# Score products of a cross-attention kernel on 64-row halves of TensorE

### What is the reference?

```python
def attention(target, source, mask, Wq, bq, Wk, bk, Wv, bv):   # target = layernorm(x)
    q = einsum('oc,bct->bot', Wq, target) + bq                 # k, v alike, from source
    dot = einsum('bhdt,bhds->bhts', q, k) / sqrt(8)
    m = mask_t * mask_s
    dot = m * dot - (1.0 - m) * 1e6
    amap = softmax(dot, axis=-1) * m
    return einsum('bhts,bhds->bhdt', amap, v)

def ffn(x, w_gate, w_up, w_down):      # mx_linear: both operands quantized in blocks of 32
    return mx_linear(silu(mx_linear(x, w_gate)) * mx_linear(x, w_up), w_down)

x = x + attention(layernorm(x), ctx, mask, ...)
x = x + ffn(layernorm(x), w_gate, w_up, w_down)
```

### What was edited?

Each product of `qk1` and `qk2` takes only the 64 partitions of its head, from `qs` and from `ks`. The zero blocks of `qs` and the eight memsets that wrote them are left out. `qk2` has four products of 256 columns in a unit where it had two of 512; a bank of it now holds the two neighbouring heads (i2) of one half (e), and no longer the two halves of one i2, and the exponential and `values` follow that. In `qk1` the number and the order of the products, which alternate between the halves, stay; in `qk2` both products of half 0 come first, then both of half 1.

```diff
@@ -102,7 +102,7 @@
         qk_f = sb("qk_f", [C, 2, 2, PC])
         qk_r = sb("qk_r", [C, 2, 2, PC])
         qk_p = sb("qk_p", [C, 2, 2, 3, PC], BF16)
-        qs = sb("qs", [128, QR, H2, 2, T], BF16)
+        qs = sb("qs", [128, QR, H2, T], BF16)
         ks = [sb(f"ks{g}", [128, H2, (b1 - b0) * T], BF16) for g, (b0, b1) in enumerate(GROUPS)]
         sg = sb("sg", [128, 2, 512])
         v_s = sb("v_s", [128, B * TH, HEADS, HD + 1])
@@ -181,7 +181,7 @@
         ld_x = [sem(f"ld_x{p}") for p in range(PAIRS)]
         ld_c = [sem(f"ld_c{p}") for p in range(PAIRS)]
         ld_wf = [sem(f"ld_wf{i}") for i in range(3)]
-        pool = sem("pool"); ones_set = sem("ones_set"); ring_zero = sem("ring_zero");
+        pool = sem("pool"); ones_set = sem("ones_set");
         idents = sem("idents"); halves = sem("halves"); v_ones = sem("v_ones")
         fill_zero = sem("fill_zero"); o_zero = sem("o_zero"); smc_done = sem("smc_done")
         wt_done = sem("wt_done"); wt_copied = sem("wt_copied"); mt_done = sem("mt_done")
@@ -283,9 +283,9 @@
             bank = o_bank[0] if b + X_LAG < STEPS else o_bank[1]
             return bank[:, 256:256 + T // 2].bitcast(BF16)
 
-        def s_room(b, n, i2):
-
-            return r_bank[1][:, i2, :] if b >= B - LAG and n % 2 == 1 else s_bank[i2][:, :]
+        def s_room(b, n, e):
+
+            return r_bank[1][:, e, :] if b >= B - LAG and n % 2 == 1 else s_bank[e][:, :]
 
         def blocks(ap):
             return ap.rearrange("p (n k) -> p n k", k=MXB)
@@ -354,7 +354,7 @@
                 sp.wait_ge(q_wr[b // 2], 64)
                 half = slice(T * (b % 2), T * (b % 2 + 1))
                 for e in range(2):
-                    sp.dma_start(qs[ROWS * e:ROWS * (e + 1), b % QR, :, e, :],
+                    sp.dma_start(qs[ROWS * e:ROWS * (e + 1), b % QR, :, :],
                                  q_rows_d[b // 2][:, :, H2 * e:H2 * (e + 1), half].rearrange("j d g t -> (j d) g t")
                                  ).then_inc(q_rd[b % QR], 16)
 
@@ -421,7 +421,7 @@
                 sp.wait_ge(shift_wr, 16 * (b + 1))
                 for e in range(2):
                     row = ROWS * e + SHIFT_ROW
-                    sp.dma_start(qs[row:row + 3, b % QR, :, e, :], shift_d[b, e]
+                    sp.dma_start(qs[row:row + 3, b % QR, :, :], shift_d[b, e]
                                  ).then_inc(shift_rd[b % 2], 16)
 
             def att_write(b):
@@ -509,12 +509,6 @@
             rstd_of(0, 2, 2)
             gp.dma_start(bv_row[:, :], bv.rearrange("(a c) -> a c", a=1)).then_inc(ld_bv, 16)
             gp.memset(v_s[:, :, :, HD:HD + 1], 1.0).then_inc(v_ones, 1)
-            def zero_ring(i):
-
-                for e in range(2):
-                    gp.memset(qs[ROWS * e:ROWS * (e + 1), i, :, 1 - e, :], 0.0).then_inc(ring_zero, 1)
-                    gp.wait_ge(ring_zero, 2 * i + e + 1)
-
 
             def remainder(p, i, n):
                 gp.wait_ge(hi_done, n)
@@ -531,14 +525,7 @@
             gp.affine_select(out=ident_b[:, :], in_=ident_b[:, :], compare_op=ALU.not_equal, fill=1.0,
                              base=0, pattern=[[-1, 128]], channel_multiplier=1).then_inc(idents, 1)
             rstd_of(2, 4, 4)
-            gp.wait_ge(v_ones, 1)
-            gp.wait_ge(idents, 2)
-            gp.wait_ge(rstd_done, 2)
-            zero_ring(0)
             rstd_of(4, B, 5)
-            gp.wait_ge(rstd_done, 3)
-            for i in range(1, QR):
-                zero_ring(i)
 
             for p in range(2, PAIRS):
                 for i in range(2):
@@ -781,13 +768,13 @@
                 b = k - LAG
                 for n in range(UNITS):
                     if 0 <= b < B:
-                        for i2 in range(2):
-                            u = 2 * (UNITS * b + n) + i2
+                        for e in range(2):
+                            u = 2 * (UNITS * b + n) + e
                             act.wait_ge(qk2_done, u + 1)
                             if u >= PR:
 
                                 act.wait_ge(pv_done, (u - PR) // 2 + 1)
-                            act.activation(probs[:, u % PR, :, :], s_room(b, n, i2).rearrange("p (e t) -> p e t", t=T),
+                            act.activation(probs[:, u % PR, :, :], s_room(b, n, e).rearrange("p (i t) -> p i t", t=T),
                                            ACT.Exp, scale=1.0 / SQRT_HD).then_inc(exp_done, 1)
                     if n == 0 and batch(k - 1, X_LAG) is not None:
                         copy_x_rows(batch(k - 1, X_LAG))
@@ -1236,16 +1223,16 @@
                     pe.wait_ge(k_rd[g], 32)
                 if n == 0:
                     pe.wait_ge(q_rd[b % QR], 32 * (b // QR + 1))
-                    pe.wait_ge(ring_zero, 2 * min(b + 1, QR))
                 if m == 0:
                     pe.wait_ge(smc_done, 1)
                 if m >= 2:
                     pe.wait_ge(max_done, m - 1)
                 for i2 in range(2):
                     for e in range(2):
+                        rows = slice(ROWS * e, ROWS * (e + 1))
                         last = pe.matmul(r_bank[m % 2][:, e, S * i2:S * (i2 + 1)],
-                                         qs[:, b % QR, 2 * h4 + i2, e, 128 * th:128 * th + 128],
-                                         ks[g][:, 2 * h4 + i2, cols_of(b)], start=True, stop=True)
+                                         qs[rows, b % QR, 2 * h4 + i2, 128 * th:128 * th + 128],
+                                         ks[g][rows, 2 * h4 + i2, cols_of(b)], start=True, stop=True)
                 last.then_inc(qk1_done, 1)
 
             def qk2(b, n):
@@ -1261,13 +1248,16 @@
                 if b == B - LAG and n == 1:
 
                     pe.wait_ge(max_done, UNITS * B)
-                for i2 in range(2):
+                for e in range(2):
                     if u >= 1:
 
-                        pe.wait_ge(exp_done, 2 * (u - before) + i2 + 1)
-                    pe.matmul(s_room(b, n, i2), ks[g][:, 2 * h4 + i2, cols_of(b, 128, 128 * sh)],
-                              qs[:, b % QR, 2 * h4 + i2, :, :].rearrange("p e t -> p (e t)"),
-                              start=True, stop=True).then_inc(qk2_done, 1)
+                        pe.wait_ge(exp_done, 2 * (u - before) + e + 1)
+                    rows = slice(ROWS * e, ROWS * (e + 1))
+                    for i2 in range(2):
+                        last = pe.matmul(s_room(b, n, e)[:, T * i2:T * (i2 + 1)],
+                                         ks[g][rows, 2 * h4 + i2, cols_of(b, 128, 128 * sh)],
+                                         qs[rows, b % QR, 2 * h4 + i2, :], start=True, stop=True)
+                    last.then_inc(qk2_done, 1)
 
             def values(b, n):
 
@@ -1291,7 +1281,7 @@
                 for j in range(4):
                     e, i2 = j % 2, j // 2
                     last = pe.matmul(o_bank[g // 2][32 * j:32 * j + HD + 1, T * (g % 2):T * (g % 2 + 1)],
-                                     v_s[:, TH * b + sh, H2 * e + 2 * g + i2, :], probs[:, (2 * u + i2) % PR, e, :],
+                                     v_s[:, TH * b + sh, H2 * e + 2 * g + i2, :], probs[:, (2 * u + e) % PR, i2, :],
                                      start=(sh == 0), stop=(sh == 1))
                 last.then_inc(pv_done, 1)
 
```

### What does the profiler show before the change?

One profiled execution on the slowest core, in us unless ns is written; L12 is line 12 of the kernel. 1 busy time (PEld: TensorE's weight loads), 2 busy tenths in 40 slices (PEclk: granted clock), 3 DMA queues, 4 the chain that ended last, 5 costly groups with the idle time before them and its releaser, 6 DMA issues.

```text
span 244.7 us, 3913 instructions
## 1 busy us (share of the span) xinstructions
PE 178.8 (73%) x1268; PEld 83.1 (34%) x1268; DVE 197.6 (81%) x372; ACT 126.4 (52%) x245; POOL 149.2 (61%) x165
## 2 busy tenths in 40 slices
PE   2356549898899961899599899948796459567564
PEld 1114325556343320243243343312222115335353
DVE  5779148799999942999989989999855999799840
ACT  3332200235776750577578778765788315444422
POOL 4356960076277531867686544889973677977850
PEclk9999999999999995699999999997999877988979
DMA  5997999994849994160160612121022100000001
GB/s 148 301 303 181 218 279 268 206 337 159 266 91 329 218 270 101 31 130 23 37 122 24 120 30 47 31 48 33 25 52 48 27 24 0 23 21 24 21 21 64
DMA packets 32491, 28.77 MB, mean 118 GB/s; under 512 B 5760, under 2 KB 31384, under 8 KB 32088
## 3 DMA queue, kind: packets, MB, share of 16 engines
q1 hardware_dynamic: 32296, 28.26, 44.5%
q0 software_dynamic: 176, 0.28, 0.4%
HBM read 19.55 MB, written 11.08 MB: 125 GB/s over the span
## 4 chain that ended last, share of the span: by engine, by line
DVE 24%; PE 23%; DMA 22%; issue 14%; POOL 9%; ACT 3%; SPq 3%; POOLq 0%; ACTq 0%; DVEq 0%
DVE negmax L936 10%; PE o_bank L1293 6%; DMA att_d<-o_sb 6%; POOL qk_p L624 5%; PE r_bank L1246 5%; DMA den_c<-att_d 4%; PE s_bank L1268 4%; DMA ks<-k_rows_d 3%; DMA fill_d<-wf 2%; DMA bias<-in_L_xattn_bq 2%; POOL cs L614 2%; DMA shift_d<-shift_t 2%; ACT probs L790 2%; DMA k_rows_d<-fill_d 2%; DVE shift_p L956 2%
## 5 line engine op out<-in xcount | busy, mean ns | idle before, releaser
L936 DVE TENSOR_REDUCE negmax<-r_bank 128x4 f32<-128x1024 f32 x64 | 77.4, 1214 | 9.6 <-PE r_bank L1246 9.6
L790 ACT ACTIVATE probs<-s_bank 128x512 f32<-128x512 f32 x112 | 60.9, 598 | 31.1 <-PE s_bank L1268 30.9
L1246 PE MATMUL r_bank<-ks,qs 128*128 128x256 bf16 x256 | 42.1, 292 | 12.0 <-issue 10.6
L1293 PE MATMUL o_bank<-probs,v_s 128*9 128x256 f32 x512 | 40.4, 388 | 4.7 <-ACT probs L790 3.3
L1268 PE MATMUL s_bank<-qs,ks 128*128 128x512 bf16 x112 | 35.7, 394 | 3.8 <-DMA qs<-shift_d 3.1
L1246 PEld LDWEIGHTS r_bank<-ks,qs 128*128 128x128 bf16 x256 | 21.8, 102 | 31.7 <-issue 21.4
L1342 PE MATMUL r_bank<-qk_f,x_qt 128*128 128x512 bf16 x64 | 18.4, 429 | 13.2 <-DVE xn L1063 11.9
L555 POOL TENSOR_TENSOR qk_r<-wf,w_am 128x512 f32<-128x512 f32 x12 | 13.4, 1119 | 22.6 <-DVE w_am L996 22.6
L561 POOL TENSOR_TENSOR qk_r<-qk_r 128x512 f32<-128x512 f32 x12 | 15.4, 1281 | 7.9 <-DVE qk_r L1056 7.9
L1293 PEld LDWEIGHTS o_bank<-probs,v_s 128*9 128x9 f32 x512 | 7.8, 88 | 32.2 <-issue 18.9
L745 ACT ACTIVATE sg<-r_bank 128x512 f32<-128x512 f32 x16 | 9.6, 597 | 16.1 <-PE r_bank L1342 15.9
(11 more groups left out here) (121 smaller groups left out, 336.9 us busy)
## 6 DMA issues: line engine op xcount, KB each, us to landing
qs<-q_rows_d SPq DMA_DIRECT2D x16, 256.0 KB, 5.5
ks<-k_rows_d SPq DMA_DIRECT2D x4, 512.0 KB, 6.5
ks<-k_rows_d SPq DMA_DIRECT2D x2, 1024.0 KB, 10.1
k_rows_d<-qk_p SPq DMA_DIRECT2D x4, 384.0 KB, 4.0
q_rows_d<-qk_p SPq DMA_DIRECT2D x4, 384.0 KB, 3.7
att_d<-o_sb SPq DMA_DIRECT2D x32, 36.0 KB
cs<-in_ctx SPq DMA_DIRECT2D x4, 256.0 KB, 6.1
xs<-in_x SPq DMA_DIRECT2D x4, 256.0 KB, 6.0
```

The lines of the kernel that those rows point to most:

```text
L790: act.activation(probs[:, u % PR, :, :], s_room(b, n, i2).rearrange("p (e t) -> p e t", t=T), ACT.Exp, scale=1.0 / SQRT_HD).then_inc(exp_d ...
L936: ve.tensor_reduce(negmax[:, b % 2, th, :, 2 * g:2 * g + 2], r_bank[m % 2][:, :, :].rearrange("p e (i s) -> p e i s", s=S), op=ALU.max, ax ...
L1246: last = pe.matmul(r_bank[m % 2][:, e, S * i2:S * (i2 + 1)], qs[:, b % QR, 2 * h4 + i2, e, 128 * th:128 * th + 128], ks[g][:, 2 * h4 + i2, ...
L1293: last = pe.matmul(o_bank[g // 2][32 * j:32 * j + HD + 1, T * (g % 2):T * (g % 2 + 1)], v_s[:, TH * b + sh, H2 * e + 2 * g + i2, :], probs ...
```

### What were the times without the change?

| | |
|---|---|
| time, median of 3 runs | 245.81 us (245.66 to 247.41) |
| profiled execution, span | 244.7 us |
| TensorE busy | 178.8 us (73%) |
| VectorE busy | 197.6 us (81%) |
| ScalarE busy | 126.4 us (52%) |
| GpSimd busy | 149.2 us (61%) |
| `qk1` products, L1246 | 256 of 128x256, 42.1 us |
| `qk2` products, L1268 | 112 of 128x512 into `s_bank`, 35.7 us |
| row maxima, L936 | 64, 77.4 us |

### What did the forecast say?

Less TensorE work was taken to count only where TensorE sets the pace, with VectorE pacing 147.6 to 157 us. The terms 0.3 + 0.8 + 0.9 = 2.0 us less gave 243.8 us, range 241.0 to 247.0.

### What happened to the run time?

Change in run time: +1.7%.

The changed kernel takes 249.78 us (median of 4 runs, 246.35 to 251.52) where the kernel before took 246.32 us (4 runs, 245.66 to 247.41): the ratio is 1.017, with a 95% interval of 1.009 to 1.025. It is slower; whether by 2% or more the interval leaves open. Executions of one and the same kernel spread by up to 3.4% here; the ratios leave the longest ones out, the medians are of all.

What follows compares the result with a forecast made beforehand.

Steps and rivals of the forecast that it cites:

- the halves run side by side: Score products on the two row halves overlap: four products take about 0.3 us, the transposed ones about 0.35, a unit 1.2.
- My slower case: Halves don't overlap: 0.11 us more in some 40 units of transposed scores, giving 250 us; slower by over 1% had chance 0.15.
- the loop belongs to VectorE: Between 147.6 and 157 us VectorE is busy throughout, so shorter score products save only 0.3 us in all in the loop.
- the memsets were free: The memsets, 14.4 us on GpSimd in the first 35 us, are off the chain; dropping them saves nothing.
- the gain between 62.8 and 80 us: TensorE paces this stretch; a unit falls from 1.52 to 1.2 us, so about 0.8 us may reach the att_d write's landing.
- the rest of the loop: 0.3 us saved at VectorE's few pauses in the loop, and 0.9 us over 16 units from 166 to 185 us.

### Why was the prediction wrong?

**The main cause.** TensorE's clock fell to 1.2 GHz in most of 44 to 71 us (mean 0.62 instead of 1.00). There the float32 projections and the score products then set the pace, which VectorE and transfers had set before: the first exponentials began 3.4 us late (66.64 us instead of 63.27), the first write of the attention output 3.4 us late, the span was 3.3 us longer. The profiled executions of all ten kernels agree: where the mean clock of this stretch was 0.75 or less, the first write was issued at 82.3 us or later and the span was 247.4 us or longer; where it was 0.81 or more, 79.9 us at the latest, and 244.7 us at most. "Row scores" are the products whose maxima VectorE takes, "transposed scores" those for the exponential.

| kernel | clock, 44 to 71 us | first write, us | span, us | runs of 249 us or more |
|---|---|---|---|---|
| before | 1.00 | 79.2 | 244.7 | 2 of 73 |
| whole change | 0.62 | 82.6 | 248.0 | 3 of 4 |
| whole change, memsets put back | 0.63 | 84.2 | 249.6 | 6 of 10 |
| whole change, row scores doubled in the first two batches | 0.94 | 79.0 | 242.7 | 1 of 12 |
| whole change, row scores doubled in the six later batches | 0.62 | 83.4 | 247.4 | 5 of 6 |
| whole change, row scores full in the first two batches | 1.00 | 77.9 | 244.3 | 1 of 12 |
| whole change, transposed scores full in the first batch | 0.64 | 84.0 | 248.7 | 6 of 6 |
| row scores alone on halves | 0.81 | 79.9 | 244.1 | 4 of 12 |
| transposed scores alone on halves | 0.75 | 82.3 | 250.1 | 7 of 12 |
| the same, transposed scores doubled | 0.75 | 84.0 | 252.0 | 8 of 12 |

**Why the clock fell is shown in part.** In the first two batches TensorE computes only the row scores and the projections. On halves the row scores make it idle more: it waited 0.85 to 0.89 us for VectorE in front of them near 35 us (before 0.42 to 0.47) and 0.91 us for ScalarE at 46.7 us (before 0.69 us, at 48 us). With the full-height row scores put back in those two batches, and all the other score products on halves, the kernel took 246.8 us, against 249.8 with the whole change and 246.3 before. With the half-height row scores of those two batches computed twice, all else as in the whole change, it took 245.2 us; with those of the six later batches computed twice, 249.95 us. So filling the first two batches takes the loss of the whole change away, and filling the others doesn't. That isn't the whole account: see what is open.

**Right: the halves run side by side.** I expected four products to take 0.3 us instead of 0.54, the transposed ones 0.35. The timelines of TensorE in the loop, at the full clock (start us, length us; a group's length includes the last product's way through the array), before and then after:

```profile
138.93 0.61 PE L1246 MATMUL r_bank<-ks,qs 128*128 128x256 bf16 x4
139.38 0.59 PE L1268 MATMUL s_bank<-qs,ks 128*128 128x512 bf16 x2
```

```profile
139.19 0.39 PE L1233 MATMUL r_bank<-ks,qs 64*128 64x256 bf16 x4
139.42 0.38 PE L1257 MATMUL s_bank<-qs,ks 64*128 64x256 bf16 x4
139.73 0.62 PE L1283 MATMUL o_bank<-probs,v_s 128*9 128x256 f32 x8
```

From the start of the row scores to the next product it is 0.23 us instead of 0.45, and the transposed scores take 0.31 us to theirs. (Where a product over all 128 rows follows the row scores, it is 0.32 us instead of 0.44.) The Trainium skill says so too (TensorE: Matmul & The Clock Gate, section "Why this matters for your kernels": small-K products in distinct row groups run concurrently); the trace agrees, for two groups of 64 rows. My slower case, that they would not overlap, named 250 us, about what was measured, by luck: its mechanism did not occur.

**Right: the loop belongs to VectorE.** I took only 0.3 us there. Between 98 and 166 us VectorE was busy for 64.1 us of 68 after and 65.5 before, although the clock was 0.87 instead of 0.97. Thin units at the low clock still fit under VectorE.

**Right: the memsets were free.** Put back into the changed kernel, it took 249.6 us.

**Wrong: the gain between 62.8 and 80 us.** I took 1.2 us for a unit instead of 1.52, and 0.8 us less at the write of the attention output. From the first exponential to the first write it is 15.9 us before (63.3 to 79.2) and 16.0 us after (66.6 to 82.6). The low clock up to 71 us is not the whole reason: with the full-height row scores put back in the first two batches the clock was full in this stretch, and it took 16.1 us; with the row scores doubled there, 15.4 us. So the gain was 0.5 us at most. VectorE was busy for 17.81 of the 18 us from 62 us on before the change, and for 18.00 of the 18 us from 61 us on in each of these two controls: it set the pace, not TensorE.

**Wrong by what was left out: 44 to 62 us.** I gave the stretch no term, as one in which VectorE and transfers, not TensorE, set the pace. VectorE led by next to nothing. Before the change a unit of value projection and row scores took 1.17 us (44.28 to 45.45 us), a row maximum 1.19 us (3.58 us for three). At the low clock a unit took 1.98 us, with row scores at half their work, and the float32 projections of q and k, both together, 3.7 us instead of 1.7. This is the step that failed: I subtracted work from TensorE and held its clock fixed, where less work can cost the clock. The Trainium skill has the general rule (TensorE: Matmul & The Clock Gate, section "What's actually happening": the throttled state is the default, and activity releases it). The trace agrees by the lengths of the products: TensorE was busy without a break from 36.8 us, a value projection went from 0.79 to 0.49 us at 43 to 44 us, and the clock fell at 47.2 us, within the pause of 0.91 us; it came back at 54 us, fell again in the next such pause, at 57.4 us, and stayed at 1.2 GHz until about 71 us. Before the change it kept 2.4 GHz through its pauses of 0.69 us.

**About right: the rest of the loop.** I took 0.3 us for its middle and 0.9 us for its end. From the first to the last write of the attention output it is 107.4 us instead of 108.3, 0.9 us less. The end, from its first transposed scores to its last values, gave 0.6 us of that (169.20 to 187.16 us, before 166.03 to 184.60): two exponentials of 0.6 us fill a unit, as I had it.

**A term nobody had.** The feed-forward, which the change doesn't touch, took 58.0 us instead of 57.2 behind the last write, at a mean clock of 0.79 instead of 0.88. One pair of traces shows it, no more.

**Open.** Two kernels don't fit the account that sparse row scores alone bring the low clock. With the row scores alone on halves the kernel should have lost as much; it took 246.5 us (ratio 0.993 to 1.003), with 5 of 12 runs at 248.7 us or more. With the transposed scores alone on halves it should have lost nothing; it had a ratio of 1.002 but a median of 249.4 us, and in its trace the clock fell at 55.5 us, behind the same products as in the kernel before, where it held. So the clock can fall with full-height row scores too. With the change slow runs are more frequent, as the last column above says; but the fall neither needs the change nor comes with half of it every time. Each kernel has one trace, so how often the clock fell in the other runs isn't known. Why full-height transposed scores make the loss rarer while the row scores are on halves isn't known either: having them in the first batch alone did not help (250.6 us).

### What carries over to other kernels?

Taking work from TensorE where another engine leads is not free: look up which stretches have only a small lead, what TensorE's clock does there, and what its work there would cost at 1.2 GHz. Leave such a stretch dense, and thin the products only where the other engine leads at either clock. A control that adds the removed work back, in one stretch at a time, tells clock from work. Count how many of some dozen executions are slow, for before and after alike: here three or four executions fixed neither kernel's time, and one trace of each did not say how often its clock falls.

### What did the runs show of the hardware?

- Added work can make a kernel faster: 64 repeated products in the first two batches took it from 249.8 to 245.2 us.
- The mean clock of a run says little by itself. With those repeated products it was 0.895 in the profiled run, before the change 0.944, and the first was faster by 2 us of span (242.7 and 244.7 us); what counts is the clock in the stretch where TensorE leads. It also counts as full the time ahead of 43 us, in which the lengths of the products say 1.2 GHz.
- The clock fell within a pause of 0.91 us, at 47.2 us, behind 9.9 us in which TensorE was busy without a break (36.8 to 46.7 us); with the transposed scores alone on halves it fell within a pause of 0.69 us, such as the kernel before had passed at full clock.
- Executions of the kernel before lay between 241.9 and 250.1 us (35 runs in one session), far wider than its first three (245.66 to 247.41 us) had let expect.
